# A two-layer Swin block kernel: the orders of all five engines written anew

### Which function is being tuned?

```python
h = roll(_ln(x, ln1_g, ln1_b), (-3, -3))          # windows of 49 tokens
q, k, v = split(h @ qkv_w + qkv_b)
attn = softmax(einsum(q * scale, k) + rel_bias + mask)
x = x + roll(einsum(attn, v) @ proj_w + proj_b, (3, 3))
m = gelu(_ln(x, ln2_g, ln2_b) @ fc1_w + fc1_b)      # 96 -> 384
m = _ln(m, ln3_g, ln3_b)                          # layer 0 only
return x + m @ fc2_w + fc2_b                      # 384 -> 96
```

### What was edited?

The five `body` functions are laid out anew, with other strip offsets (PE from 5 to 11; LAST is 11), and `BANKS` with them. On PE the eight attends of both layers stand in one run, and the scores of layer 0 stand last in the body, so that the loop goes on with the first half of layer 1's scores. The chains on DVE and POOL are cut into pieces of their own (`maxima` and `subtract`, `reciprocals` and `multiply`, `bnstats`, `bnaggr` and `vareps`, `third_copy` to `third_eps`, `center` and `scale`, `squares` to `square_total`), so that other work can stand between the links. ACT's `turned` is split likewise. `reciprocals` writes the two halves of 49 partitions one after the other, two instructions in the place of one over 113; DVE no longer fills two PSUM banks with ones at the start. `center` waits for `s_var` too. No matmul, no activation and no transfer is added or removed.

```diff
-LAST = 6
+LAST = 11
...
-        BANKS = [("v0", 2, 2), ("T12", 5, 3), ("k0", 2, 5), ("T13", 5, 1), ("oT0", 3, 2), ("q0", 2, 3),
+        BANKS = [("v0", 1, 6), ("f2_0", 3, 7), ("sc13", 4, 2), ("sc14", 4, 4), ("sc15", 4, 0), ("T10", 4, 6),
...
-            def shift(x, L, u):
+            def maxima(x, L, u):
+                if x.exists(ns):
+                    dve.wait_ge(s_s[L], x.count(UNITS[L], u + 1))
+                    dve.tensor_reduce(negmax[:, unit_buffer(L, u), :], ...
+
+            def subtract(x, L, u):
...
-            def normalise(x, L):
+            def reciprocals(x, L):
                 if x.exists(ns):
                     dve.wait_ge(s_pv[L], x.count(UNITS[L], UNITS[L]))
+                    for half in HALF:
+                        there = slice(half, half + TOK)
+                        dve.reciprocal(rden[L][there, :], ...).then_inc(s_rd[L], 1)
+
+            def multiply(x, L):
+                if x.exists(ns):
                     n, hd = PAIRS * NH[L], HD[L]
-                    g = ps[bank_of[f"o{L}"]]
-                    dve.reciprocal(rden[L][:, :], free(g[0:SP, hd:hd + 1], (hd + 1, n))).then_inc(s_rd[L], 1)
-                    dve.wait_ge(s_rd[L], x.count(1, 1))
+                    dve.wait_ge(s_rd[L], x.count(2, 2))
...
```

More of the change, by code:

```diff
@@ L357, in body @@
             def body(i):
[L358 to L366, removed]
+                s4, s5, s6, s8, s11 = Strip(i, 4), Strip(i, 5), Strip(i, 6), Strip(i, 8), Strip(i, 11)
+                load(s4)
+                load_residual(s6)
+                spread_v(s6, 0)
+                store(s11)
+                variants(s5, 0)
+                variants(s8, 1)
+                keep(s8)
+                spread_v(s8, 1)
             iterate(sp, body)
@@ L583, in body @@
[L583 to L611, removed]
+                s5, s6, s7, s8, s9, s10, s11 = Strip(i, 5), Strip(i, 6), Strip(i, 7), Strip(i, 8), Strip(i, 9), Strip(i, 10), Strip(i, 11)
@@ new lines, in body @@
+                scores(s9, 1, (0, 1, 2))
+                v(s6, 0)
+                fc2(s8, 0)
+                scores(s9, 1, (3, 4, 5))
+                probs_turn(s9, 1, 0)
+                xT(s5, "A0")
+                fc2(s11, 1)
+                probs_turn(s6, 0, 0)
+                probs_turn(s9, 1, 1)
+                q(s5, 0)
+                probs_turn(s9, 1, 2)
+                probs_turn(s9, 1, 3)
+                k(s5, 0)
+                xT(s7, "M0")
+                probs_turn(s6, 0, 1)
@@ new lines, in body @@
+                probs_turn(s9, 1, 4)
+                probs_turn(s9, 1, 5)
+                xT(s10, "M1")
+                attend(s6, 0, 0)
+                attend(s6, 0, 1)
+                attend(s9, 1, 0)
+                attend(s9, 1, 1)
+                attend(s9, 1, 2)
+                attend(s9, 1, 3)
+                attend(s9, 1, 4)
+                attend(s9, 1, 5)
+                xT(s8, "A1")
+                fc1(s7, 0, 0)
+                o_turn(s6, 0)
+                fc1(s7, 0, 1)
@@ L613, in _ @@
+                o_turn(s9, 1)
+                k(s8, 1)
+                fc1(s7, 0, 2)
+                fc1(s10, 1, 0)
+                project(s9, 1)
+                fc1(s10, 1, 1)
+                q(s8, 1)
+                project(s6, 0)
+                v(s8, 1)
+                fc1(s10, 1, 2)
+                scores(s5, 0, (0, 1))
             iterate(pe, body)
@@ L633, in table_ahead, with turned_high @@
                 act.activation(spark[n][:, :], ones[0:1, 0:1], {"Exp": ACT.Exp, "Gelu": ACT.Gelu}[n]).then_inc(s_spark[n], 1)
[L635 to L641, removed]
+            def turned_high(x, L):
+                if x.exists(ns):
+                    act.wait_ge(s_xt[f"A{L}"], x.count(1, 1))
                     if x.back().exists(ns):
@@ new lines, in body @@
+                seed(s6, 1, 2)
+                v_out(s6, 1)
+                gelu(s8, 1, 2)
+                table_ahead(s0, "Exp")
+                seed(s6, 1, 3)
+                seed(s6, 1, 4)
+                seed(s6, 1, 5)
+                v_out(s3, 0)
+                exps(s6, 1, 0)
+                exps(s3, 0, 0)
+                exps(s6, 1, 1)
+                exps(s6, 1, 2)
+                turned_high(s2, 0)
+                turned_rest(s2, 0)
+                exps(s6, 1, 3)
+                exps(s6, 1, 4)
@@ new lines, in body @@
+                probsT_out(s6, 1, 0)
+                probsT_out(s3, 0, 0)
+                probsT_out(s6, 1, 1)
+                exps(s3, 0, 1)
+                probsT_out(s6, 1, 2)
+                probsT_out(s6, 1, 3)
+                exps(s6, 1, 5)
+                k_out(s2, 0)
+                turned(s4, 0)
+                probsT_out(s3, 0, 1)
+                probsT_out(s6, 1, 4)
+                probsT_out(s6, 1, 5)
+                turned(s7, 1)
+                table_ahead(s0, "Gelu")
@@ L834, in _, with done_ahead, bnstats @@
                 done(dve.tensor_copy(xqT_high[L][C:C + 1, :], xnT[L][C:C + 1, :]))
-            def stats(x, n, ahead=False):
-                if not x.exists(ns) or n == "A0" and x.known and x.i == x.off and not ahead:
+            def done_ahead(x, n, ahead):
+                return n == "A0" and x.known and x.i == x.off and not ahead
+            def bnstats(x, n, ahead=False):
+                if not x.exists(ns) or done_ahead(x, n, ahead):
                     return
@@ L847, in stats, with bnaggr @@
                 ins.then_inc(s_bn[n], 1)
+            def bnaggr(x, n, ahead=False):
+                if not x.exists(ns) or done_ahead(x, n, ahead):
+                    return
                 dve.wait_ge(s_bn[n], x.count(2, 1))
-                dve.memset(gate[:, :], 0.0)
+                dve.memset(gate[n][:, :], 0.0)
                 for p in range(PAIRS):
@@ L852, in stats, with vareps @@
                 ins.then_inc(s_bn[n], 1)
+            def vareps(x, n, ahead=False):
+                if not x.exists(ns) or done_ahead(x, n, ahead):
+                    return
                 dve.wait_ge(s_bn[n], x.count(2, 2))
@@ new lines, in body @@
+                maxima(s2, 0, 1)
+                subtract(s2, 0, 0)
+                maxima(s5, 1, 0)
+                maxima(s5, 1, 1)
+                subtract(s2, 0, 1)
+                subtract(s5, 1, 0)
+                maxima(s5, 1, 2)
+                subtract(s5, 1, 1)
+                third_copy(s4)
+                vareps(s6, "M1")
+                third_mean(s4)
+                subtract(s5, 1, 2)
+                maxima(s5, 1, 3)
+                third_var(s4)
+                maxima(s5, 1, 4)
@@ new lines, in body @@
+                third_eps(s4)
+                subtract(s5, 1, 3)
+                subtract(s5, 1, 4)
+                maxima(s5, 1, 5)
+                low_part_qk(s1, 0)
+                subtract(s5, 1, 5)
+                finish1(s7)
+                finish0(s4)
+                bnstats(s4, "A1")
+                bnaggr(s4, "A1")
+                vareps(s4, "A1")
+                low_part(s3, 0)
+                reciprocals(s2, 0)
+                low_part(s6, 1)
+                multiply(s2, 0)
@@ new lines, in body @@
+                bnstats(s0, "A0")
+                bnaggr(s0, "A0")
+                reciprocals(s5, 1)
+                multiply(s5, 1)
+                low_part_qk(s4, 1)
+                vareps(s0, "A0")
+                residual(s5, 1)
+                bnstats(s5, "M1")
+                residual(s2, 0)
+                bnstats(s2, "M0")
+                bnaggr(s2, "M0")
+                bnaggr(s5, "M1")
+                vareps(s2, "M0")
+                maxima(s1, 0, 0)
+            bnstats(Strip(0, 0), "A0", ahead=True)
@@ L980, in _ @@
+            bnaggr(Strip(0, 0), "A0", ahead=True)
+            vareps(Strip(0, 0), "A0", ahead=True)
             dve.wait_ge(s_tables[0], 32)
```

248 lines of the change are left out of this document (105 added, 143 removed), and 12 rows, old and new, of the table BANKS.

### What does the profiler show before the change?

One profiled execution on the slowest core, in us unless ns is written; L12 is line 12 of the kernel. 1 busy time (PEld: TensorE's weight loads), 2 busy tenths in 40 slices (PEclk: granted clock), 3 DMA queues, 4 the chain that ended last, 5 costly groups with the idle time before them and its releaser, 6 DMA issues.

```text
span 6496.8 us, 288677 instructions
## 1 busy us (share of the span) xinstructions
PE 6430.3 (99%) x97836; PEld 5929.2 (91%) x97836; DVE 5350.0 (82%) x19240; ACT 5702.6 (88%) x12312; POOL 4516.1 (70%) x4617
## 2 busy tenths in 40 slices
PE   6999999999999999999999999999999999999999
PEld 5999999999999999999999999999999999999998
DVE  5888888888888888888888888888888888888886
ACT  5888888888888888888888888888888888888887
POOL 4676767676767676777777777767676767676764
PEclk8999999999999999999999999999999999999998
DMA  2111111111111111111111111111111111111111
GB/s 68 51 51 50 51 50 51 50 50 50 51 50 51 50 52 49 52 49 51 50 50 50 50 51 50 51 50 51 49 51 50 51 50 51 50 50 50 51 50 36
DMA packets 604534, 327.88 MB, mean 50 GB/s; under 512 B 449916, under 2 KB 603902, under 8 KB 604094
## 3 DMA queue, kind: packets, MB, share of 16 engines
q1 hardware_dynamic: 603992, 322.32, 18.9%
q10 hardware_dynamic: 486, 4.82, 0.2%
HBM read 82.89 MB, written 38.54 MB: 19 GB/s over the span
## 4 chain that ended last, share of the span: by engine, by line
PE 98%; DVE 1%; issue 0%; ACT 0%; POOL 0%; DMA 0%; SPq 0%; DVEq 0%; ACTq 0%; POOLq 0%
PE ps L407 22%; PE ps L558 17%; PE ps L504 13%; PE ps L471 10%; PE ps L422 8%; PE ps L425 7%; PE ps L423 7%; PE ps L450 6%; PE ps L528 6%; PE ps L565 2%; PE ps L401 0%; DVE wfc_high L817 0%; DVE negmax L881 0%; DMA kM<-kT 0%; DMA wproj<-in_wproj 0%
## 5 line engine op out<-in xcount | busy, mean ns | idle before, releaser
L1000 POOL TENSOR_TENSOR rstdA<-var_epsA,minus_half 98x4 f32<-98x4 f32 x512 | 521.3, 1018 | 1348.7 <-DVE var_epsA L854 1348.6
L885 DVE TENSOR_TENSOR shifted<-ps,negmax 113x392 f32<-113x392 f32 x2048 | 1160.6, 567 | 241.7 <-DVE negmax L881 54.6
L881 DVE TENSOR_REDUCE negmax<-ps 113x8 f32<-113x392 f32 x2048 | 1144.6, 559 | 218.0 <-PE ps L471 217.9
L703 ACT ACTIVATE probsT<-ps 98x392 f32<-98x392 f32 x2048 | 959.4, 494 | 343.4 <-PE ps L407 342.8
L696 ACT ACTIVATE probs<-shifted 113x392 f32<-113x392 f32 x2048 | 1044.6, 522 | 125.2 <-DVE shifted L885 124.5
L407 PE MATMUL ps<-ident,probs 113*98 113x113 f32 x8192 | 1076.2, 264 | 9.5 <-ACT probs L696 8.1
L688 ACT ACTIVATE ps<-table 113x392 f32 (+1 forms) x2048 | 941.5, 499 | 28.4 <-DVE x_mid L908 2.4
L504 PEld LDWEIGHTS ps<-vM,probsT 98*49 98x49 f32 x32768 | 816.7, 125 | 137.7 <-issue 73.8
L504 PE MATMUL ps<-vM,probsT 98*49 98x18 f32 (+1 forms) x32768 | 899.6, 202 | 0.1
L407 PEld LDWEIGHTS ps<-ident,probs 113*98 113x98 f32 x8192 | 823.9, 130 | 47.9 <-ACT probs L696 12.5
L720 ACT ACTIVATE hid<-ps,bfc 128x392 f32<-128x392 f32 x1536 | 786.0, 586 | 14.8 <-PE ps L425 8.8
(11 more groups left out here) (105 smaller groups left out, 15058.1 us busy)
## 6 DMA issues: line engine op xcount, KB each, us to landing
kM<-kT SPq DMA_DIRECT2D x512, 85.8 KB
vM<-vA SPq DMA_DIRECT2D x1024, 41.3 KB
vM<-vA SPq DMA_DIRECT2D x1024, 38.3 KB
x_in<-in_x SPq DMA_DIRECT2D x256, 147.0 KB
x_again<-in_x SPq DMA_DIRECT2D x256, 147.0 KB
kM<-kT SPq DMA_DIRECT2D x1024, 36.8 KB
x_keep<-x_next SPq DMA_DIRECT2D x256, 147.0 KB
out_y<-y_out SPq DMA_DIRECT2D x256, 147.0 KB
```

What stands on the lines that cost most here:

```text
L703: act.activation(probsT[:, unit_buffer(L, u), :, :, :], free(ps[bank_of[f"T{L}{u}"]][0:PT, 0:1], (SP, 4), (64, 2), (1, TOK)), ACT.Copy).th ...
L881: dve.tensor_reduce(negmax[:, buf, :], s, AX.X, ALU.max, negate=True).then_inc(s_mx[L], 1)
L885: dve.tensor_tensor(shifted[0:SP, buf, :].rearrange("p (h k) -> p h k", k=TOK), s, free(negmax[:, buf, 0:1], (1, 8), (0, TOK)), ALU.add).t ...
L1000: pool.tensor_tensor(rstd[n][:, :], var_eps[n][:, :], minus_half[:, :], ALU.pow).then_inc(s_rstd[n], 1)
```

### What were the times without the change?

| | |
|---|---|
| median of three runs | 6497.58 us |
| the profiled execution | span 6496.8 us |
| PE busy | 6430.3 us, 99% of the span |
| weight loads busy | 5929.2 us, 91% |
| ACT, DVE, POOL busy | 88%, 82%, 70% |
| DMA | 19% of the 16 engines, 50 GB/s |
| TensorE clock, mean over the span | 0.993 of 2.4 GHz |
| chain that ended last | PE 98%, DVE 1% |

### What happened to the run time?

The edit saved 1.4% of the run time.

The changed kernel takes 6410.6 us in the median of three executions (6405.6, 6410.6 and 6412.5), the one before in the same runs 6498.6: a ratio of 0.9863, 95% interval 0.9849 to 0.9876. That is 88 us or 1.4% less, where 6410 was forecast. A fourth execution of the changed kernel took 12,383 us, at a granted clock of 1.000; with it the median is 6411.5, it counts in no ratio, and no trace of it was kept that could explain it. The profiled execution has a span of 6408.8 us and a mean granted clock of 0.993, as before.

The account below looks back on a forecast made before the run. PE, busy 99% of the span, was taken as the bound: 24.92 - 0.41 - 0.25 + 0.10 + 0.20 = 24.56 us a strip, 92 us less over 256 strips, 7 more for fill and drain; stated 6410 us, range 6320 to 6475.

Parts of the forecast that it names:

- Parts 1 and 2: PE's gains a strip: fewer changes between wide and tiled pieces, -0.41 us, and late releases that go, -0.25 us.
- Part 2: Late starts on PE at layer 0's project (0.10), layer 0's scores (0.08) and layer 1's o_turn (0.07) go: 0.25 us.
- Part 3 (a): New late release: layer 1's o_turn on PE waits for DVE's o_norm1, 0.10 us a strip (0 to 0.35).
- Part 3 (b): New stall at the loop's turn behind layer 0's scores, PE's queue being 15 ahead: 0.20 us (0 to 0.40).
- Part 4: Four more DVE reciprocals (0.7 us of work), chains cut in links, and ACT's and POOL's work cost nothing.
- Part 5: Fill and drain, with finish1 half a strip later: +7 us in all, from -5 to +15.
- Rival 1: Both new releases are hidden, at o_turn and the loop's turn: 24.26 us a strip, 6335 us; chance 0.25.
- Rival 3: Slower: the run of attends starves layer 1's o_turn; a DVE chain 0.7 us longer uses up the gain; chance 0.07.
- Rival 4: Changes of tiling are hidden, only the late releases count: within 0.2% of before; chance 0.04.

Follow-up runs that it names:

- a: Changed kernel with the first norm's statistics of layer 0 moved on DVE behind layer 1's multiplication and low part: 6350.4 us, ratio 0.9776.
- b: Changed kernel with layer 0's small scores opening PE's loop body instead of closing it, order of matmuls kept: 6393.2 us, ratio 0.9838.
- d: Changed kernel with layer 0's last fc1 chunk ahead of layer 1's o_turn and its first between layer 1's attends, two banks exchanged: 6432.5 us.
- f: Kernel before the change with layer 0's o_turn one piece earlier, ahead of the last probs_turn: 6495.9 us, ratio 0.9996.
- g: As f, with PSUM banks 1 and 2 also exchanged so the moved o_turn writes bank 1: 6503.1 us, ratio 1.0001.
- e: Changed kernel with the edits of a and b together: 6340.6 us, ratio 0.9755.

### Why was the prediction right, and which of its terms were not?

**Parts 1 and 2, the gain.** The period fell by 0.37 us. The new late releases take back 0.29 by PE's rows (0.19 + 0.04 at `o_turn`, 0.06 at the scores) or 0.25 + 0.07 = 0.32 by the periods of a and b. So 0.66 to 0.69 were won, where 0.41 + 0.25 = 0.66 was predicted. Prices that stand in the rows above: `fc2` without scores behind it -0.09; transposes to attends 0.43 (3019.49 to 3019.92) instead of 0.34 (3017.99 to 3018.33); attends in one run -0.24. d shows such a price by an edit, b the one between the scores. One that I had not listed is `v` right behind scores, 0.78 (3008.12 to 3008.90) where the same eight matmuls take 0.69 behind transposes in before's trace. It does not enter the difference, since `v` stood right behind scores once in the kernel before too (3020.96).

**Part 2, the reason.** It holds as a sum, because the changed kernel removes all of it at once: its earlier `k` or `q` of layer 0 stands at 3016.07 on PE and the scores that use it one period on, at 3006.41 + 24.55 = 3030.96, 15 us later, where it was 5.7 (`k` at 3004.02). My reading that `project` was late by its own account, and that this was worth 0.10, fell by f and g. No run tests the 0.07 that I had put on layer 1's `o_turn` by itself.

**Part 3 (a), the mis-sized term.** Predicted 0.10 us (0 to 0.35), measured 0.23 by the rows and 0.25 by a. The chain behind the attends was right: 0.12 us to the start of DVE, 1.45 to its next instruction behind the multiplication (3019.66 to 3021.11 in a), 0.14 to PE on top, 1.71 against the 1.7 predicted, and PE's cover is 1.87 (3019.54 to 3021.41 in a) against 1.9. The step that failed is "DVE must by then also be through with layer 0's two reciprocals and multiplication, a `low_part` and the first norm's statistics. I estimate these at 2.4 us (two pieces like `o_norm`, the rest small), which layer 1's attends (2 x 1.21) just cover". They take 3023.49 - 3020.91 = 2.58 us, of which the statistics are 1.06 and not small; DVE begins them only 0.22 us after layer 0's last attend (3019.92, and 0.77 for its attends in the trace); and layer 1's attends cover 2.28 us (3020.69 to 3022.97), not 2.42. Less the 0.12 of the hand-over that is 0.4 us late at the start of the chain; the 0.16 by which PE's cover exceeds the chain (1.87 less 1.71) leaves 0.24 at its end.

**Part 3 (b), the other one.** Predicted 0.20, measured 0.06 to 0.07. The step that failed is "if the queue is again 15 ahead". It was 25 ahead. The two errors, some 0.14 us too little and 0.14 too much, cancel: 0.30 predicted, 0.29 to 0.32 measured. That is luck, and the time was hit within 1 us partly by it: either error alone would have moved it by some 36 us.

**Part 4.** Nothing that was costed at nothing shows on PE, but for the statistics, which count in (a). The count was off: it is two more reciprocals a strip, not four (19752 - 19240 = 512 DVE instructions over 256 strips), and DVE's busy time did not rise by 0.7 us a strip but fell by 0.9, from 5350.0 to 5112.1 us in all.

**Part 5.** +7 predicted, +5.8 measured: the span less 256 periods went from 118.2 to 124.0 us.

**Rivals.** Rival 1, with both releases hidden, is what e comes to: 6335 predicted for it, 6340.6 measured. Rival 3 named the right chain; its excess over the cover was 0.2 us, not 0.7. Rival 4, changes of tiles that cost nothing, is refuted by d.

### What carries over to other kernels?

Where an engine is busy 99% of the time, measure start to start: prices of tile changes and late releases of 0.1 us stand only there, and one of them is 26 us in 256 strips. Before a late start is booked as a loss, look for a later one that hangs on the same producer; along a path of fixed length (here `k`, its copy, its transfer, the scores) only the last wait counts, and mending an earlier one gives nothing. When several results are pushed together, write down what the consumer's helper engine does between them with a duration for each instruction; the small ones were 1.06 us, and moving them behind the urgent ones gave 60 us for two lines.

### What did the runs show of the hardware that was not expected?

- A late release can cost more than the wait. In the changed kernel the pass ahead of the late `o_turn` is 0.19 us longer, and `o_turn` itself is 0.04 us longer as well, in each strip; both go when the wait goes (a). At the late `o_turn` of f the second part is only 0.01 (0.40 against 0.39 in g).
- How far PE's queue runs ahead of the engine is no fixed number in these traces: about 15 matmuls at the turn with transposes ahead of PE, about 25 behind small scores. Whether either is as far as it can get, no run shows.
